# A fused graph-attention and FFN layer: side work of VectorE, GpSimd and ScalarE reordered, filling of TensorE spread anew

**Trace summary.** One profiled execution on the slowest core, in us unless ns is written; L12 is line 12 of the kernel. 1 busy time (PEld: TensorE's weight loads), 2 busy tenths in 40 slices (PEclk: granted clock), 3 DMA queues, 4 the chain that ended last, 5 costly groups with the idle time before them and its releaser, 6 DMA issues.

```text
span 1889.4 us, 39524 instructions
## 1 busy us (share of the span) xinstructions
PE 1814.5 (96%) x14801; PEld 1095.9 (58%) x14801; DVE 1148.1 (61%) x3191; ACT 919.8 (49%) x1665; POOL 731.9 (39%) x992
## 2 busy tenths in 40 slices
PE   6789999999999999999999999999999999999989
PEld 3465655656566565655656565565656656565554
DVE  6765765747566574765747566574766647476550
ACT  3536455454554545455454545545355454545532
POOL 4324435334342433435343343433344343443512
PEclk9879999999999999999999999999999999999989
DMA  5311111011111101111011111101111110111000
GB/s 170 86 39 26 38 36 33 23 27 33 32 38 27 38 14 32 38 36 33 24 26 33 32 38 32 37 15 30 35 36 35 28 22 31 32 38 34 15 14 17
DMA packets 124013, 66.12 MB, mean 35 GB/s; under 512 B 100666, under 2 KB 123796, under 8 KB 123796
## 3 DMA queue, kind: packets, MB, share of 16 engines
q1 hardware_dynamic: 123796, 63.20, 13.8%
HBM read 25.01 MB, written 12.58 MB: 20 GB/s over the span
## 4 chain that ended last, share of the span: by engine, by line
PE 69%; DVE 17%; issue 5%; POOL 4%; ACT 2%; DMA 2%; SPq 1%; POOLq 0%; DVEq 0%; ACTq 0%
PE psum L1276 42%; PE psum L1342 10%; PE psum L1569 4%; PE psum L1442 4%; POOL x L577 3%; PE psum L1284 2%; DVE bn L914 2%; DVE space_g L1083 2%; PE psum L1558 2%; POOL rstd L513 1%; PE psum L1611 1%; DMA vB<-space_v 1%; DVE space_q_lo L1034 1%; PE psum L1467 1%; PE psum L1602 1%
## 5 line engine op out<-in xcount | busy, mean ns | idle before, releaser
L521 POOL TENSOR_TENSOR hT_lo<-space_g,hT_hi 128x512 f16<-128x512 f32 x192 | 222.3, 1158 | 386.6 <-ACT hT_hi L659 386.6
L1276 PE MATMUL psum<-space_n,w_hi 128*128 128x512 f16 x1152 | 345.1, 381 | 1.9 <-DVE space_n L935 1.6
L1342 PE MATMUL psum<-w_hi,hT_lo 128*128 128x384 f16 x768 | 251.3, 327 | 0.0
L1342 PE MATMUL psum<-w_hi,hT_hi 128*128 128x384 f16 x768 | 251.2, 327 | 0.0
L1342 PE MATMUL psum<-w_lo,hT_hi 128*128 128x384 f16 x768 | 251.2, 327 | 0.0
L513 POOL TENSOR_TENSOR rstd<-ve,minus_half 128x1 f32<-128x1 f32 (+1 forms) x192 | 116.1, 605 | 311.0 <-DVE neg_mean L923 308.9
L658 ACT ACTIVATE space_g<-psum,vecs 128x512 f32<-128x512 f32 x192 | 132.0, 688 | 196.3 <-PE psum L1276 196.1
L1276 PE MATMUL psum<-space_n,w_lo 128*128 128x512 f16 x576 | 219.2, 381 | 0.0
L1276 PEld LDWEIGHTS psum<-space_n,w_hi 128*128 128x128 f16 x1152 | 107.6, 98 | 138.0 <-issue 17.3
L1008 DVE TENSOR_TENSOR space_u<-psum,space_u 128x768 f16<-128x768 f32 x64 | 60.8, 950 | 158.1 <-ACT space_u L719 158.1
L998 DVE TENSOR_TENSOR space_p<-psum,mask 128x768 f32<-128x768 f32 x64 | 61.3, 958 | 151.0 <-PE psum L1442 151.0
(11 more groups left out here) (247 smaller groups left out, 4173.3 us busy)
## 6 DMA issues: line engine op xcount, KB each, us to landing
vB<-space_v SPq DMA_DIRECT2D x256, 49.5 KB, 2.0
xin<-x_dram SPq DMA_DIRECT2D x16, 768.0 KB, 4.7
kB<-space_k SPq DMA_DIRECT2D x256, 48.0 KB, 2.2
out_dram<-resid SPq DMA_DIRECT2D x64, 192.0 KB, 1.9
hT_hi<-L_ffn_W_dram SPq DMA_DIRECT2D x4, 576.0 KB, 4.2
adj_in<-adj_dram SPq DMA_DIRECT2D x16, 128.0 KB, 4.5
hT_lo<-L_ffn_W_dram SPq DMA_DIRECT2D x3, 576.0 KB, 4.0
hT_hi<-L_gnn_Wv_dram SPq DMA_DIRECT2D x1, 576.0 KB, 5.9
```

Source lines behind the costliest of these rows:

```text
L521: pl.tensor_tensor(hT[1][:, m, :], gel[m % 2][:, :], hT[0][:, m, :], ALU.subtract)\
L1276: last = pe.matmul(o, lhs(k, a), rhs(k, b), start=(n == 0), stop=(n == total_ - 1))
L1342: last = pe.matmul(bank(6 + t % 2, width=D), hT[a][:, m, t * P:(t + 1) * P], w_2[b][:, m, :], start=(n == 0), stop=(n == 3 * HC - 1))
```

**Timings so far.**

- time, median of 3 runs: 1892.63 us (1892.57 to 1893.94)
- the profiled execution: 1891.48 us, span 1889.4 us
- TensorE busy: 1814.5 us, 96% of the span
- VectorE busy: 1148.1 us, 61%
- ScalarE busy: 919.8 us, 49%
- GpSimd busy: 731.9 us, 39%
- granted TensorE clock, mean: 0.984 of full speed
- chain that ended last: TensorE 69%, VectorE 17%, issue 5%, GpSimd 4%

**Task.**

```python
x = x + graph_attention(layernorm(x), adj)            # 12 heads, masked by adj, +beta*adj
n = layernorm(x) * g1 + b1
score = sigmoid(n @ Wr + br)
idx = 10 nodes of lowest score per graph              # routed to attention
attn_out = attention(n) @ Wo + bo                     # used for the routed nodes
pooled = sum(score / sum(score) * n)
mix_out = (n + score * pooled) @ Wm + bm              # used for all other nodes
h = x + where(routed, attn_out, mix_out)
out = h + gelu((layernorm(h) * g2 + b2) @ W1 + bf1) @ W2 + bf2
```

**Patch.**

`FILL` keeps its sum of 24 and places the parts differently. On VectorE the addition of the first tile of the FFN result (`sum_of(0)`) comes before the last low half of the first attention's probabilities (`turned(3)`); the four tiles of next group's statistics (`y_stats`) move from before the ranking and before the gathered low half to the softmax of the second attention; the gathered low half no longer waits for the pooled high half. On GpSimd, the clearing of `space_g` waits for `z_set` in place of `bc_ps` and stands ahead of the four additions of `bf2_bc` to `x1`; the mask of the next group is set ahead of its normalisation. On ScalarE, one pooled copy is made ahead of the gathered one, and the other two pooled copies read the first instead of PSUM.

```diff
-        FILL = [4, 1, 1, 2, 2, 1, 1, 3, 1, 2, 2, 2, 1, 0, 0, 0, 1, 0]
+        FILL = [4, 2, 1, 3, 2, 1, 0, 1, 1, 2, 3, 2, 1, 0, 0, 0, 1, 0]
...
             def prepare(g):
-                for t in range(TILES):
-                    norm(norm1, t, g, s["stats1"], s["norm1"])
-
                 pl.wait_ge(s["adj_in_"], count(g, 16, 16))
                 rest(0)
                 pl.tensor_scalar(mask[:, :, :], adj_in[:, :, :], 0.0, MASKED, ALU.is_le, ALU.mult)\
                   .then_inc(s["mask0_set"], 1)
+                for t in range(TILES):
+                    norm(norm1, t, g, s["stats1"], s["norm1"])
...
+                pl.wait_ge(s["z_set"], count(g, 1, 1))
+                rest(1)
+                pl.memset(space_g[0:SROWS, :, :], 0.0).then_inc(s["p2z_clear"], 1)
                 for t in range(TILES):
                     pl.wait_ge(s["hid_ready"], count(g, TILES, t + 1))
                     pl.tensor_tensor(x1[:, t, :], x1[:, t, :], bf2_bc[:, :], ALU.add).then_inc(s["x1b_set"], 1)
-
-                pl.wait_ge(s["bc_ps"], count(g, 1, 1))
-                rest(1)
-                pl.memset(space_g[0:SROWS, :, :], 0.0).then_inc(s["p2z_clear"], 1)
...
                 act.wait_ge(s["gp_ps"], count(g, 1, 1))
+                act.copy(pooled(pool[0], 0), gp_pooled).then_inc(s["pool_hi"], 1)
                 act.copy(gathered(gat[0]), gp_gathered).then_inc(s["gat_hi"], 1)
-                for i in range(3):
-                    last = act.copy(pooled(pool[0], i), gp_pooled)
+                act.wait_ge(s["pool_hi"], count(g, 2, 1))
+                for i in range(1, 3):
+                    last = act.copy(pooled(pool[0], i), pooled(pool[0], 0))
                 last.then_inc(s["pool_hi"], 1)
...
                 weighted(2)
+                sum_of(0)
                 turned(3)
...
                 v2_low(2)
                 also(2)
-                sum_of(0)
...
                 v2_low(3)
                 also(2)
-                if more:
-                    y_stats(g + 1, 0)
-                    y_stats(g + 1, 1)
...
                 also(1)
-                if more:
-                    y_stats(g + 1, 2)
-                    y_stats(g + 1, 3)
 
                 dve.wait_ge(s["gat_hi"], count(g, 1, 1))
-                dve.wait_ge(s["pool_hi"], count(g, 1, 1))
                 dve.tensor_tensor(gathered(gat[1]), gp_gathered, gathered(gat[0]), ALU.subtract).then_inc(s["gat_lo"], 1)
+                dve.wait_ge(s["pool_hi"], count(g, 2, 2))
...
                                   ALU.subtract).then_inc(s["p2_shift"], 1)
+                if more:
+                    y_stats(g + 1, 0)
                 also(2)
                 dve.wait_ge(s["p2_exp"], count(g, 1, 1))
...
                 last.then_inc(s["p2_set"], 1)
+                if more:
+                    y_stats(g + 1, 1)
+                    y_stats(g + 1, 2)
...
                 last.then_inc(s["p2T_lo"], 1)
+                if more:
+                    y_stats(g + 1, 3)
```

**Outcome.** Run time stayed within half a per cent, down by 0.22%.

The changed kernel took 1887.49 us (median of 10 runs, 1885.76 to 1891.18), the kernel before 1891.53 us (10 runs); the ratio is 0.9978, with a 95% interval of 0.9968 to 0.9988. That is 4.0 us or 0.2% faster. The prediction was 1884 us.

What follows compares the result with a forecast made beforehand. TensorE, busy for 96% of the span, was taken as the bound. Savings of 18 us in its waits, less 6 us and 3 us for two new waits, gave 1892.6 - 9 = 1883.6, forecast as 1884 us, between 1868 and 1895 us.

Steps and rivals of the forecast that it cites:

- Gathered low half: TensorE's wait for the gathered low half: two tiles of statistics ahead of it go, saving half of 7.7 us, so 4 us.
- Probabilities of the second softmax and the value DMA: TensorE's waits in the second attention: parts moved there save 6 of 8.0 us for the probabilities, 5.5 us for the DMA.
- Transposed low half: TensorE's wait for the transposed probabilities' low half: a part longer than the wait saves half of it, 3 us.
- The first tile's residual addition: VectorE's 0.46 us addition, now ahead of the probabilities' last low half: some 0.2 us net reaches TensorE, costing 3 us.
- A new wait for Z: Ahead of the gather, 2.9 us of filling against a 3.1 us ranking chain plus 0.2 us hand-over: 0.4 us a group, 6 us.
- The 117 us given for a group: The prediction's starting figure for the length of one group: about 117 us.
- The price of a slower outcome: Thinner filling ahead of the gather costs 1 us a group, the gathered low half another 0.6: 1898 us; slower by over 0.2%: 0.18.

**Why the prediction was right in direction and half wrong in size.**

The forecast was 1884 us, 8.6 us below the 1892.6 us known then; measured were 1887.5 us against 1891.5, 4.0 us less. The direction and the range (1868 to 1895 us) held. The sum did not: TensorE's idle time fell by 16.7 us where 9 us net were forecast, and a cost that was not forecast, a lower clock, took 11.1 us of it back. That 1887.5 lies so near to 1884 is in part luck: at the full clock 14 groups became 18.8 us shorter, twice the net forecast, and the added falls of the clock gave 17.1 us back.

- **The main cause.** The change shortens a group in which the clock stays at 2.4 GHz from 112.55 to 111.21 us. But TensorE's clock falls to 1.2 GHz, mostly for 3.4 us, behind the gather's 24 short matmuls in 13 of 15 groups, 4 of 15 before, and a group with a fall takes about 112.67 us. With six longer matmuls, one part taken from ahead of the second attention's scores, put into the middle of the gather the falls were gone and the same order took 1871.6 us in place of 1887.5: 15.9 us, four times what the change itself brought. With the part taken from ahead of the second softmax's transposition instead there was no fall either (1876.3 us). Groups of about that length (111.7 to 112.4 us) with an uncut gather, in the changed order with the old list of parts, met 5 falls in 15, so the length alone doesn't explain it. In the prediction the clock stood nowhere.
- **Gathered low half: half of 7.7 us was taken off.** All of it went, since ScalarE's two copies and VectorE's key low halves now end ahead of TensorE. This term was too small by 4 us.
- **Probabilities of the second softmax and the value DMA: 11.5 us were taken off.** Both waits went in every group but the first, where no part can cover them; between 150 and 1790 us that is 5.0 and 2.7 us, 7.7 together. The first group's share, 5.3 us before, grew to 6.5 us. The terms were read from the whole span and held that share too.
- **Transposed low half: 3 us were taken off.** This step held: the part put ahead of the first probability product took away the wait of 0.25 us there, 3.8 us in 15 groups.
- **The first tile's residual addition, 3 us against the change.** This came too, a little larger: ahead of the last probability product there is a new wait of 0.28 us, 4.2 us in 15 groups. The two make the total of this wait look unchanged, 6.6 us before and 7.0 after; with the changed order and the old list of parts both waits are there, 11.0 us in all.
- **A new wait for Z of 0.4 us a group.** Z is the matrix, made by VectorE's ranking, by which the gather picks its rows. The wait came, 0.31 us in each of 15 groups: the two parts taken from between the summed scores and the gather leave VectorE's ranking chain uncovered. The hand-over had been put at 0.2 us; Z is ready at 890.90 us and the gather starts 0.05 us later.
- **A wait that was left out.** The wait for the low half of the normalised rows fell from 7.2 to 4.3 us.
- **A start that was left out.** The mask of the first group, made by GpSimd in time that was idle, lets its later clearings end 1.44 us earlier. VectorE's copies, which stand still until they end, are done sooner, and the first scores start at 40.7 us and not at 43.8; six kernels with this order had them at 40.7 to 41.8 us, two without it at 43.6 and 43.8. That the mask is the cause was not tested alone.
- **A premise.** The 117 us given for a group were wrong; steps from gather to gather are 112.2 to 113.8 us in the kernel before, the first one aside. No term of the sum used it.
- **The price of a slower outcome.** It was given as 1898 us. Against the forecast, 1 us in place of 0.4 for Z and another 0.6 us for the gathered low half are 18 us in 15 groups, so 1902 us by its own terms; neither cost came.

The Trainium skill, TensorE: Matmul & The Clock Gate, section HAM oscillation, tells of a kernel whose clock falls over and over behind waits for DMA, and counts half the throttled time as its cost. The trace roughly agrees with the half: 3.4 us at 1.2 GHz lengthen a group by 1.46 us. It does not show waits as the cause here: with the wait for Z taken away the clock fell behind 9 gathers in one execution, with TensorE busy through each.

What stays open is why the same instructions draw a fall in one group and not in the next. The time at which the gather comes seems to have a part in it: adding 0.97 us of work to each group took the falls from 13 groups to 6 and cost 7 us, not 15.5. But neither forecast of that run was met, and no run here set the time of the gather alone. It is open too whether the wait for Z makes falls likelier, and the new list of parts was not tried with the old order on VectorE.

**What to carry to other kernels.**

When TensorE is busy nearly throughout, as here for 96% of the span, compare busy time and granted clock as well as waits: here 16.7 us of idle went and 11.1 us came back inside "busy". Before taking longer matmuls away from about a run of short ones, look for the granted clock behind it, and consider spreading some of the longer ones into the run; the same list of parts with one moved there was worth more than the whole reorder. Take that part from where it covers no wait: in the kernel before, a part moved into the gather from just behind it lengthened the wait for the gathered low half from 0.65 to 1.21 us, and the kernel took 1900.2 us. Read terms for waits by group and by place, not as totals over the span: the first group, which has nothing to fill with, counts there too, and a wait that goes can hide behind one that comes.

**What had not been expected of the hardware.**

- The clock fell behind 24 short single-precision matmuls though TensorE hardly idled: 0.31 us ahead of them, or not at all with one more part of the second FFN product ahead of the gather.
- In the changed kernel the falls repeat: from the sixth group on, each group takes 112.5 to 112.8 us, and each gather meets a fall again.
- VectorE's multiplications that make the diagonal stood still while GpSimd added rows: four took 3.12 us beside four GpSimd additions, and 0.74 us once these came later. VectorE's busy time fell by 37.6 us over the span, 37.2 of them here. In the kernel before, TensorE did not wait for the diagonal. In the changed kernel its product of the diagonal comes sooner; with multiplications of 3.12 us the diagonal would have ended at 887.71 us and held up the product that starts at 887.13 (an estimate from the lines below).

The timelines of the diagonal, before and after:

```profile
889.09 3.12 DVE L1083 TENSOR_SCALAR space_g<-ident,score 128x64 f32<-128x64 f32 x4
889.25 3.86 POOL L597 TENSOR_TENSOR x<-x,bf_bc 128x384 f32<-128x384 f32 x4 [3.27 <-ACT space_k L769]
```

```profile
884.59 0.74 DVE L1083 TENSOR_SCALAR space_g<-ident,score 128x64 f32<-128x64 f32 x4
...
887.13 0.59 PE L1526 MATMUL psum<-space_g,ones 128*128 128x256 f32 x2
...
892.01 3.85 POOL L599 TENSOR_TENSOR x<-x,bf_bc 128x384 f32<-128x384 f32 x4
```

The Trainium skill, SBUF — State Buffer, section SBUF: two separate sides, says that VectorE and GpSimd share one pair of ports, which an instruction holds to its end while the other engine's blocks; on VectorE this holds for instructions in a two-port mode or with two operands from SBUF. The trace agrees with the blocking, 3.12 us against 0.74 us for the same four instructions; in which mode they ran it does not show.
